# Two-layer graph network: second layer reordered by chunk of destinations, score vectors and slice weights folded

### Which function is being tuned?

```python
# graph attention; n = 625, edges from src to dst; hp of x's layer norm
hp = (layernorm(x) @ W).reshape(n, 4, 64)
e = leaky_relu(einsum(hp[src], a_src) + einsum(hp[dst], a_dst), 0.2)      # per edge and head
alpha = softmax of e over the edges of one dst
x = x + segment_sum(hp[src] * alpha, dst)
# slice attention; per head h of 8
t = layernorm(x)
fx, xm = t @ W_fx + b_fx, t @ W_x + b_x                                   # 512 columns each
sw = softmax((xm_h @ W_slice + b_slice) / clip(temperature, 0.1, 5))      # over 64 slices
tok = einsum('nc,ng->gc', fx_h, sw) / (sw.sum(0) + 1e-5)
q, k, v = tok @ W_q, tok @ W_k, tok @ W_v
out = (softmax(q @ k.T / 8) @ v)                                          # 64 slices x 64
x = x + concat_h(sw @ out) @ W_out + b_out
```

### What does the change do?

Attention's steps go by chunk of destinations instead of by head, and what follows for a chunk (division, norm, transposes, slice scores, softmax, tokens) is issued between later steps of attention, at fixed distances in steps. The last norm's reciprocal square root is made on GpSimd by three Newton steps from an integer first guess. The source and destination scores come from W times the score vectors (val, vah) instead of from hp; slice scores come from W_x times W_slice over the temperature (wph, wpl), which replaces xm; query and key are one matrix product (wqk). Slice tokens are summed transposed, with their norm in row 64 of one bank, so that the reciprocal is of 512 values on one partition. Weights load, and GpSimd splits them, before the experts end. The warming products before the last norm are gone, those of the third norm are 10 instead of 18, and those behind the tokens are fewer.

```diff
-TURN_LAG = 3
-GATHER_LAG, SUMS_LAG, TOK_LAG = 1, 3, 2
+GATHER_LAG = 2
+SUMS_AT, NORM_AT, TURN_AT, SCORES_AT, MID_AT, TOKENS_AT = 6, 7, 8, 9, 10, 12
+ALL_STEPS = STEPS - HEADS1 + TOKENS_AT + 2
+NEWTON = 3
+def due(j, behind):
+    c, r = divmod(j - behind, HEADS1)
+    return c if r == 0 and 0 <= c < CH else None
...
 # GpSimd
+    def root(c):
+        w, y = T.nw[:, c, 0:1], T.nb[:, c, 1:2].bitcast(F32)
+        pool.wait_ge(S.norm_step, NORM_STEPS * (c + 1))
+        for i in range(NEWTON):
+            (y*y, times w, times -0.5 plus 1.5, times y: four operations of 128x1, each waits for the one before)
+        (two more: -mean * y)
+    root(0)
+    for c in range(CH):
+        if c + 1 < CH:
+            root(c + 1)
+        weigh(c)
...
 # ScalarE
-    for j in range(HEADS1 * CH):
-        h, c = divmod(j, CH)
+    for j in range(ALL_STEPS):
+        if due(j, SUMS_AT) is not None:
+            sums_T(due(j, SUMS_AT))
+        if due(j, SCORES_AT) is not None:
+            normed_T(due(j, SCORES_AT))
+        if due(j, TOKENS_AT + 1) is not None:
+            weights_T(due(j, TOKENS_AT + 1))
+        if j < STEPS:
+            probabilities(j)
+        if j == 0:
+            take_hp()
+        if j + 2 < HEADS1:
+            source_scores(j + 2)
+        if 0 < j <= STEPS:
+            probs_T(j - 1)
+        if 2 <= j < 2 + KD:
+            folded_high(j - 2)
+        if due(j, TURN_AT) is not None:
+            normed(due(j, TURN_AT))
+        if due(j, MID_AT) is not None:
+            slice_weights(due(j, MID_AT))
...
 # TensorE
+    for j in range(ALL_STEPS):
+        if j < STEPS:
+            turn(j)
+        if 0 <= j - GATHER_LAG < STEPS:
+            gather(j - GATHER_LAG)
+        if j < STEPS:
+            turn_rest(j)
+        if 1 <= j < 1 + KD:
+            fold(j - 1)
+        if j == 1 + KD:
+            fold_bias()
+        if due(j, SUMS_AT) is not None:
+            turn_sums(due(j, SUMS_AT))
+        if due(j, TURN_AT) is not None:
+            turn_normed(due(j, TURN_AT))
+        if due(j, SCORES_AT) is not None:
+            slice_scores(due(j, SCORES_AT))
+        if due(j, MID_AT) is not None:
+            fx_mid(due(j, MID_AT))
+        if due(j, TOKENS_AT) is not None:
+            tokens(due(j, TOKENS_AT))
...
 # VectorE
+    def attended(c):
+        sums = R.flat[:, 2048:2048 + HEADS1 * (HD1 + 1)].rearrange("p (h d) -> p h d", h=HEADS1)
+        dve.wait_ge(S.turned_done, c + 1)
+        V.tensor_scalar(T.den[:, c, 0, :], sums[:, :, HD1], 1e-16, None, ALU.add).then_inc(S.norm_step, 1)
+        V.reciprocal(T.den[:, c, 1, :], T.den[:, c, 0, :]).then_inc(S.norm_step, 1)
+        for h in range(HEADS1):
+            x = T.X[:, c, h * HD1:(h + 1) * HD1]
+            V.scalar_tensor_tensor(x, sums[:, h, 0:HD1], T.den[:, c, 1, h:h + 1], x, ALU.mult, ALU.add).then_inc(S.norm_step, 1)
+        (bn_stats, bn_aggr, variance + eps, shift right by one, RSQRT_BITS minus that)
+    for j in range(ALL_STEPS):
+        if due(j, SCORES_AT) is not None:
+            normed_low(due(j, SCORES_AT))
+        if j + 1 < STEPS:
+            leaky(j + 1)
+        if j < STEPS:
+            masked(j)
+        if 3 <= j < 3 + KD:
+            folded_low(j - 3)
+        if j == 3 + KD:
+            folded_bias()
+        if due(j, NORM_AT) is not None:
+            attended(due(j, NORM_AT))
+        if due(j, MID_AT) is not None:
+            off_maximum(due(j, MID_AT))
+        if due(j, MID_AT + 1) is not None:
+            mid(due(j, MID_AT + 1))
+            sums(due(j, MID_AT + 1))
+    dve.wait_ge(S.tok_done, CH)
+    V.tensor_scalar(T.nrm[HD2:HD2 + 1, 0, :], R.banks[HD2:HD2 + 1, 7, :], 1e-5, None, ALU.add).then_inc(S.nrm_step, 1)
+    V.reciprocal(T.nrm[HD2:HD2 + 1, 1, :], T.nrm[HD2:HD2 + 1, 0, :]).then_inc(S.nrm_step, 1)
+    V.tensor_tensor(T.tok[:, :], R.banks[0:HD2, 0, :], T.tokS[:, :], ALU.mult).then_inc(S.tok_ready, 1)
```

More of the change, by code:

```diff
@@ new lines, in layout @@
+    T.lg = put("lg", [P, LG_RING, INNER], F32)
+    T.sm = put("sm", [P, 3, CH * HEADS2], F32)
+    T.sw = put("sw", [P, SW_RING, INNER], F32)
+    T.swT = put("swT", [P, IB, NP], F32)
+    T.one = put("one", [HD2 + 1, HD2], F32)
+    T.ats = put("ats", [SLICES, 3, HEADS2], F32)
+    T.vo = put("vo", [SLICES, HEADS2, DIM], F32)
+    T.M = put("M", [P, IB, DIM], F32)
+    assert at.pos <= over, (at.pos, over)
+    at.pos = es_pos
+    T.nrm = put("nrm", [HD2 + 1, 2, INNER], F32)
+    T.tokS = put("tokS", [HD2, INNER], F32)
@@ L573, in load_everything, with pool_prep, pe_prep, act_prep @@
     sp.wait_ge(S.stored, 48)
-W4_LOADS = 16 * 14
+PREP_POOL = ["wsl", "abd", "w3h", "w3l", *(f"a{n}" for n in range(2 * HEADS1)), *"pickh wfxh wfxl hpone fxone one bxb".split()]
+PREP_PE = """w3T wqkT wxT va wqk turn0 turn1 turn2 turn3 hp0 turn4 hp1 rows0 hp2 rows2 rows4 hp3 hp4 es0 ed es1 es2 es3
+fold0 fold1 bias""".split()
+PREP_ACT = ["w3T", "wqkT", *(f"wxT{b}" for b in range(IB)), "vah", "wqk", "std", *(f"norm{c}" for c in range(NORM_DVE, CH)),
+            *(f"high{c}" for c in range(CH)),
+            *"rows0 rows4 one0 one1 fifth1 hp0 hp2 hp4 one2 fifth2 one3 fifth3 folded0 folded1".split()]
+PREP_DVE = ["clip0", "clip1", "tcol", "temp", "bxt", "add0", "add1", *(f"stats{c}" for c in range(CH)),
+            *(f"aggr{c}" for c in range(CH)), "val", "rstd", "nmr", *(f"norm{c}" for c in range(NORM_DVE)),
+            *(f"low{c}" for c in range(CH)), *"bslice fifth0 ed folded0 folded1 bias".split()]
+NORM_STEPS = 2 + HEADS1 + 5
+def pool_prep(step):
+    return PREP_POOL.index(step) + 1
+def pe_prep(step):
+    return PREP_PE.index(step) + 1
+def act_prep(step):
+    return PREP_ACT.index(step) + 1
+def dve_prep(step):
+    return PREP_DVE.index(step) + 1
+WX_LOADS = 16 * 8
+LATE_LOADS = 16 * 3
+def due(j, behind):
+    c, r = divmod(j - behind, HEADS1)
+    return c if r == 0 and 0 <= c < CH else None
+def scores_at(j):
+    return 0 if j % 2 == 0 else 1024 - P
 A_BY_DVE = 2
@@ new lines, in act_program @@
+    for c in range(CH):
+        act.wait_ge(S.prep_pe, pe_prep(f"turn{c}"))
+        A.activation(T.xTh[:, :, c * P:(c + 1) * P], R.banks[:, c % 3, 0:DIM].rearrange("p (k n) -> p k n", k=KD),
+                     ACT.Copy).then_inc(S.prep_act, 1)
+    act.wait_ge(S.prep_pe, pe_prep("rows2"))
+    A.activation(T.esT[:, 0:4 * P], R.flat[0:2 * HEADS1, 1536:1536 + 4 * P], ACT.Copy).then_inc(S.prep_act, 1)
+    act.wait_ge(S.prep_pe, pe_prep("rows4"))
+    A.activation(T.esT[:, 4 * P:NP], R.flat[0:2 * HEADS1, 2048:2048 + P], ACT.Copy).then_inc(S.prep_act, 1)
@@ L1373, in pe_program @@
     mm.then_inc(S.sel_done, 1)
-    keep_clock(WARM["third_norm"], 6)
-    transpose_x(3)
-    pe.wait_ge(S.xTh_ready, 4 * CH)
-    pe.wait_ge(S.xTl_ready, 4 * CH)
-    pe.wait_ge(S.w3_ready, 3)
-    for f in range(KD):
-        for half in range(2):
-            n = slice(half * HALF, (half + 1) * HALF)
-            for k in range(KD):
-                w = slice(f * P, (f + 1) * P)
-                mm = mm3(R.banks[:, 2 * f + half, 0:HALF], T.w3h[:, k, w], T.w3l[:, k, w],
-                         T.xTh[:, k, n], T.xTl[:, k, n], start=(k == 0), stop=(k == KD - 1))
@@ L1386, in pe_program @@
[L1386 to L1399 removed]
+    pe.wait_ge(S.w3_in, 48)
@@ new lines, in pe_program @@
+    for f in range(KD):
+        for k in range(KD):
+            mm = nc.tensor.transpose(R.flat[:, 1024 + f * DIM + k * P:1024 + f * DIM + (k + 1) * P],
+                                     T.w3[:, k, f * P:(f + 1) * P], T.ident[:, :])
+    mm.then_inc(S.prep_pe, 1)
+    pe.wait_ge(S.wx_in, WX_LOADS)
+    for n in range(2):
+        mm = nc.tensor.transpose(R.banks[0:HD2, 4, n * HD2:(n + 1) * HD2], T.wqkv[:, n, :], T.ident[0:HD2, 0:HD2])
+    mm.then_inc(S.prep_pe, 1)
+    pe.wait_ge(S.yl_ready, PICKED)
@@ new lines, in pe_program @@
+    for b in range(IB):
+        for k in range(KD):
+            o = 2560 + b * DIM + k * P
+            mm = nc.tensor.transpose(R.flat[:, o:o + P], T.wx[:, k, b * P:(b + 1) * P], T.ident[:, :])
+    mm.then_inc(S.prep_pe, 1)
+    pe.wait_ge(S.prep_act, act_prep("w3T"))
+    pe.wait_ge(S.prep_pool, pool_prep(f"a{2 * HEADS1 - 1}"))
+    for k in range(KD):
+        for f in range(KD):
+            mm = nc.tensor.matmul(R.banks[:, 3, k * 2 * HEADS1:(k + 1) * 2 * HEADS1], T.w3T[:, f, k * P:(k + 1) * P],
+                                  T.abd[:, f, :], start=(f == 0), stop=(f == KD - 1))
@@ new lines, in pe_program, with turn_third @@
+    mm.then_inc(S.prep_pe, 1)
+    pe.wait_ge(S.prep_act, act_prep("wqkT"))
+    nc.tensor.matmul(R.banks[0:HD2, 4, 2 * HD2:3 * HD2], T.wqkT[:, 0, :], T.wqkT[:, 1, :], start=True,
+                     stop=True).then_inc(S.prep_pe, 1)
+    pe.wait_ge(S.prep_dve, dve_prep("add1"))
+    keep_clock(WARM["third_norm"], 7)
+    def turn_third(c):
+        if c < NORM_DVE:
+            pe.wait_ge(S.prep_dve, dve_prep(f"norm{c}"))
+        else:
+            pe.wait_ge(S.prep_act, act_prep(f"norm{c}"))
+        if c >= 3:
```

(190 more changed lines are left out.)

616 lines of the change are left out of this document (319 added, 297 removed).

### Where does the old version spend its time?

The page is one execution under the profiler, slowest core; times in us unless marked ns, Lnnn a source line. Parts: engine busy times, 40 slices in busy tenths (PEclk is TensorE's granted clock), DMA queues, the critical chain, the costliest instruction groups (busy, mean ns, idle before and its releaser), DMA issues.

```text
span 541.6 us, 7555 instructions
## 1 busy us (share of the span) xinstructions
PE 479.3 (88%) x2557; PEld 367.7 (68%) x2557; DVE 373.3 (69%) x784; ACT 315.7 (58%) x611; POOL 74.1 (14%) x83
## 2 busy tenths in 40 slices
PE   0698999989889999998969999999988788889997
PEld 0465655546666788887758878787877555488856
DVE  7999999999355345656756887886762787066642
ACT  1587799999534666647435666575433777233320
POOL 6000000000100000002032543443214000001200
PEclk9999999999999999997779999999997799999999
DMA  7011200000000320026986999999461000000001
GB/s 241 1 39 40 72 7 1 1 1 1 4 13 29 105 74 12 10 80 216 401 293 194 332 326 319 285 308 335 121 164 27 0 0 2 0 2 1 1 1 47
DMA packets 38131, 55.62 MB, mean 103 GB/s; under 512 B 3597, under 2 KB 32298, under 8 KB 37834
## 3 DMA queue, kind: packets, MB, share of 16 engines
q1 hardware_dynamic: 34456, 50.26, 27.5%
q0 software_dynamic: 2976, 4.20, 4.3%
q10 hardware_dynamic: 658, 0.64, 0.4%
HBM read 51.00 MB, written 4.08 MB: 102 GB/s over the span
## 4 chain that ended last, share of the span: by engine, by line
PE 56%; DVE 18%; DMA 9%; ACT 9%; issue 6%; DVEq 1%; SPq 1%; POOL 0%; ACTq 0%; POOLq 0%
PE PS L1132 13%; PE PS L1054 5%; PE PS L1056 4%; PE PS L1055 4%; PE PS L1440 4%; DMA w1s0raw<-in_w1T 4%; PE PS L1319 3%; PE PS L1099 3%; DVE A L1674 3%; DVE ko L1667 3%; PE PS L1061 2%; PE PS L1339 2%; ACT off L712 2%; PE PS L1307 2%; PE PS L1303 2%
## 5 line engine op out<-in xcount | busy, mean ns | idle before, releaser
L1132 PE MATMUL PS<-z,Ar 128*128 128x512 f32 x400 | 105.0, 408 | 1.7 <-ACT Ar L741 1.7
L1132 PEld LDWEIGHTS PS<-z,Ar 128*128 128x128 f32 x400 | 74.3, 188 | 19.1 <-ACT Ar L741 2.1
L741 ACT ACTIVATE Ar<-A 128x640 fp32r<-128x640 int16 x80 | 58.2, 732 | 19.1 <-PE PS L1132 14.7
L1674 DVE TENSOR_TENSOR A<-A,PS 128x480 f32 x81 | 52.5, 648 | 3.5 <-PE PS L1099 2.5
L1099 PE MATMUL PS<-ko,oh 128*128 128x480 f16 x162 | 46.9, 378 | 8.8 <-DVE ko L1667 4.8
L1667 DVE TENSOR_SCALAR ko<-iota,eT 128x480 f16<-128x480 f16 x162 | 47.8, 337 | 0.0
L712 ACT ACTIVATE off<-iotap,eT 128x128 f16<-128x128 f16 x135 | 47.2, 388 | 0.0
L637 POOL DMA_INDIRECT xg<-rows,gidx x17 | 24.4, 1435 | 133.0 <-DVE sfill L1921 108.6
L1054 PE MATMUL PS<-wh,xTh 128*128 128x512 f32 x80 | 35.7, 447 | 5.1 <-DVE z L1712 3.7
L734 ACT ACTIVATE z<-PS 128x512 fp32r<-128x512 f32 x40 | 23.8, 596 | 26.9 <-PE PS L1056 26.7
L1712 DVE TENSOR_TENSOR z<-PS,z 128x512 fp32r<-128x512 f32 x40 | 27.5, 687 | 16.4 <-ACT z L734 16.3
(11 more groups left out here) (369 smaller groups left out, 1073.7 us busy)
## 6 DMA issues: line engine op xcount, KB each, us to landing
w1s0raw<-in_w1T SPq DMA_DIRECT2D x6, 1024.0 KB, 9.4
w2s0raw<-in_w2T SPq DMA_DIRECT2D x6, 1024.0 KB, 7.6
w1s1raw<-in_w1T SPq DMA_DIRECT2D x6, 1024.0 KB, 9.5
w2s1raw<-in_w2T SPq DMA_DIRECT2D x6, 1024.0 KB, 7.4
w1s2raw<-in_w1T SPq DMA_DIRECT2D x5, 1024.0 KB, 8.9
w2s2raw<-in_w2T SPq DMA_DIRECT2D x5, 1024.0 KB, 8.2
raw<-in_L_gnn_W SPq DMA_DIRECT2D x16, 256.0 KB, 3.6
b<-b1rows SPq DMA_DIRECT2D x1, 3072.0 KB, 13.9
```

Of the source, the lines that this page charges most:

```text
L741: A.activation(T.Ar[:, j % ARING, :, :], T.A[:, :, r, c * P:(c + 1) * P], ACT.Copy).then_inc(S.a_ready, 1)
L1132: mm = nc.tensor.matmul(R.banks[:, bank, :], T.Ar[:, j % ARING, s, :], T.z[:, s, r, :, :].rearrange("p a d -> p (a d)"), start=(r == 0 and ...
L1674: V.tensor_tensor(window, window, R.banks[:, b, 0:CH * KEYS].rearrange("p (c r d) -> p c r d", c=CH, r=TYPES), ALU.add).then_inc(S.added, 1)
```

### What were the times without the change?

| what | value |
|---|---|
| median of 3 runs | 545.34 us |
| profiled execution's own time | 543.34 us |
| span in the trace | 541.6 us |
| mean granted TensorE clock | 0.962 |
| PE busy | 479.3 us, 88% |
| PE weight loads busy | 367.7 us, 68% |
| VectorE (DVE) busy | 373.3 us, 69% |
| ScalarE (ACT) busy | 315.7 us, 58% |
| GpSimd (POOL) busy | 74.1 us, 14% |
| chain that ended last | PE 56%, DVE 18%, DMA 9%, ACT 9%, issue 6% |
| 410 to 440 us: PE / DVE busy | 23.95 / 20.28 us |
| 440 to 480 us: PE / DVE busy | 34.40 / 21.96 us |
| 480 to 510 us: PE / DVE busy | 26.72 / 19.63 us |

### What was predicted before the run?

Behind the experts, VectorE's chunk work plus root waits (16 us a chunk) and a serial last chain end tokens at 508, or 500 with half the waits absorbed; with the tail's saving, midway 536 us, 8 in 10 between 524 and 548.

### What happened to the run time?

Change in run time: +5.6%.

The changed kernel takes 577.61 us, the median of 4 runs (573.05 to 583.11), against 545.24 us before on the same chip: a ratio of 1.0565 with a 95% interval of 1.0498 to 1.0633. It is 32 us slower. The ratio leaves out the slowest of the four runs, in which the whole program was over 1.5% slower than in the fastest. The profiled execution took 578.93 us, with a span of 577.0 us.

What follows compares the result with a forecast made beforehand.

Steps and rivals of the forecast that it cites:

- Sixteen microseconds a chunk: Attention loop: each chunk of destinations takes 16 us, from 13.4 us of VectorE work plus waits for GpSimd's root.
- half the waits are absorbed: Milder case for the chunks: with half of the waits absorbed, the tokens would end at 500 instead of 508 us.
- GpSimd's fourteen small operations: Norm's root in each chunk: dependent operations near 0.19 us each, 2.7 us, which VectorE waits out before its next low part.
- The tail, a gain of about 1 us: Behind the tokens: folded query-key product saves about 2.5 us, reciprocal of 512 values on one partition gives back 1 to 2.
- The end of the tokens at 508: First norm at 434, three more chunks to 482, 26 us for the last two chunks' chain: 508 instead of 511.5 us.
- The rival: Every chunk waits twice, for root and queued scores, 18 us a chunk, costly reciprocal: near 549 us; slower given 0.20.
- Attention's first transposes: Start of attention: it needs no late hp products, so these come about 6 us earlier.
- the chain of the last chunk: End of the chunks: attended sums, reciprocal square root, transpose, scores, softmax and tokens run serially; 26 us for the last two chunks.

### Why was the prediction wrong?

The prediction was 536 us, faster; measured were 577.6 us against 545.2. The main cause is the order in which each chunk's later parts stand in the engines' queues. With the same work issued one to three steps further behind, the kernel took 555.4 us instead of 577.6. The second cause is TensorE's clock: with products that nothing reads put into TensorE's waits and nothing else changed, the kernel took 562.8 us, and the tail behind the tokens 31.7 instead of 41.7 us. With both the kernel took 549.3 us. The two overlap: one alone gave 22 us, the other alone 15, both 28.

**Sixteen microseconds a chunk.** This step failed. The prediction took 13.4 us of VectorE's work a chunk and added 2.6 us of waits; measured were 21.1, 20.5 and 19.7 us, with VectorE busy for 11 to 12 of them. The work was sized a little high, and the waits came to 8 to 10 us: 5.2 us before the low part of the normed rows and 2.5 to 4.6 us before the slice softmax in each chunk. Three distances alone are 13 us more than forecast. The forecast then went 4 us below its own sum: it put 536 midway between the end that this sum gives (about 541) and one in which half the waits are absorbed (about 532). They were not.

**What VectorE waits for.** The prediction named GpSimd's fourteen small operations, 2.7 us. They take 4.8 us when VectorE's work falls between them (3.8 undisturbed), but in the loop they are not what ends the wait, except by 0.9 us in the first distance. With the twelve Newton operations left out the distances were 20.6, 21.3 and 20.2 us, as before. The wait ends with TensorE's transposes, which stand in its queue behind a turn and a gather, 1.7 us at the higher clock and 3.3 at the lower; these in turn can start only when VectorE's last scores have gone through ScalarE. VectorE then stands at the low part and makes no new scores, so the engines take turns instead of overlapping. With the parts further behind, that wait fell to 1.8 us and the distances to 14.2, 15.8 and 17.7 us. The prediction was near the mark in one respect: with TensorE kept at the higher clock GpSimd's chain ended at the same moment as turn and gather, so either of them would hold VectorE there.

**The clock was left out of the sum.** The prediction has no term for it; in the trace of before the granted clock was 1.00 from 440 us on. In the changed kernel it was 0.76 to 0.83 a chunk, 0.79 in the drain and 0.64 in the tail. It fell to the lower level after TensorE had stood: for 3.4 to 3.5 us in each of the three distances, while VectorE's last scores before its long wait were made, and for 3.6 us until 533.5 us in front of the tail. The Trainium skill, page "TensorE: Matmul & The Clock Gate", section "HAM oscillation — how this bites in real kernels", describes a kernel in which gaps between bursts of products throttle the array again before each burst. This trace agrees: the level fell again in every distance, behind TensorE's gap, and in the tail the product of values and output weights took 7.0 us for 16 instructions at the lower level, against 3.6 us with TensorE kept busy. Kept busy, the changed kernel took 562.8 us; in its trace about 4 us came from the loop, 3 from the drain and 10 from the tail. The change had itself made the filling products behind the tokens fewer.

**The tail, a gain of about 1 us.** The prediction let the folded query-key product save 2.5 us and a reciprocal on one partition give back 1 to 2. The tail grew by 11.6 us instead. Ten are the clock. The reciprocal of 512 values took 3.35 us where that of 8 values had taken 0.20, more than was allowed for it. With TensorE kept at the full clock the tail is 31.7 us, against 30.1 before, and 1.2 of these are filling products that run on past the reciprocal. So the folding about pays for the reciprocal and its product, and no gain is left.

**The end of the tokens at 508.** They ended at 535.3. The first chunk's sums came at 439.9 us instead of 434; the three distances added 13 us, and the last two chunks took 34 us instead of 26. Leaving out the Newton steps shortened this drain by 5.7 us, so there GpSimd's chain does end the wait. Why the first sums were late stays open. TensorE's clock was at the lower level from 418 to 427 us, but with TensorE kept busy there the stretch from attention's start to these sums took 25.2 to 27.1 us, against 25.4 to 26.3 without. In the changed kernel VectorE waited in it for 3.3 and 2.1 us for source scores that ScalarE copies out.

**The rival.** The way to be slower that the prediction named, two waits a chunk and a costly reciprocal, was near in kind: both waits were there, though the first was not for the root, and the reciprocal was costly. It stood at 18 us a chunk and 549 us. It was given one chance in five, and at 549 us it was still 29 us too low, since its waits were too short and it left out the clock and the long drain.

**What was right.** Attention's first transposes came 6.3 us earlier (420.3 instead of 426.6 us), where the prediction had estimated 6, and the chain of the last chunk is serial.

**What stays open.** With the later order and TensorE kept busy the ratio is still 1.0144, and from the start of attention to the tokens it takes 100.8 us against 95.4 before. The traces show what remains (chunk 0's wait of 4.5 us, VectorE busy 41 of 57 us, a drain that nothing overlaps), but whether a still better order would make the work by chunk faster than the work by head was not tried.

### What carries over to other kernels?

When work of a later stage is woven into an earlier loop, write down for every hand-off what stands ahead of it in the queue of each engine it visits. A consumer that waits in the middle of the loop also stops its own production: here VectorE waited 8 to 10 us of each 20, and the sum of busy times (12 us a chunk) said nothing of it. A part that is issued too early costs every round. Issued one to three steps later, the parts did not even lengthen the drain here (29.5 against 34.2 us). And price TensorE's products at the clock they will have: in this kernel new waits of a few microseconds were followed by products at the lower level, one group of which took 7.0 instead of 3.6 us.

### What did the runs show of the hardware that was not expected?

- A VectorE reciprocal of 1x512 float32 took 3.35 us, that of 128x8 took 0.20 us. Per element along the row this is 6 ns ((3.35 - 0.20) / 504); a tensor_scalar of the same 1x512 took 0.69 us.
- GpSimd's operations on 128x1 run 0.27 us from start to start, each waiting for the one before, and each 0.19 us long: fourteen take 3.8 us.
- GpSimd and VectorE hold each other up. VectorE's masked scores took 0.82 us alone and 1.67 us beside GpSimd's multiplication of sw, which took 1.58 instead of 1.04 us. Two of the 0.19 us operations took 0.81 and 0.65 us beside VectorE's scores. The Trainium skill, page "SBUF — State Buffer", section "Who interferes with whom", says that a VectorE instruction with two inputs in SBUF contends with a GpSimd instruction that reads SBUF; the masked scores have two such inputs, and the trace agrees.
- Products that nothing reads are not free when their place is off by a little: six of them before ready transposes took 1.3 us, most of the 1.7 us a distance that the higher clock gives, and 24 behind the tokens ran 1.2 us past the result that the next product needed.
